# An eight-core attention and expert kernel: another written-out order, one value step per group, experts by row halves

## The chip, the cores and the metric

The kernel runs on all 8 NeuronCores of one Trainium2 chip. A core has five engines that matter here: TensorE (PE in the profile, with its weight loads as PEld), VectorE (DVE), ScalarE (ACT), GpSimd (POOL) and SyncE (SP), which issues DMAs. Each engine runs its own instructions strictly in the order in which the program wrote them, and waits on semaphores that the others raise. The metric is the device time in microseconds of the slowest of the eight cores.

## The reference, cut to what matters

For x of 4 x 512 x 128 and a context of 4 x 154 x 128, with 16 heads of 8 and 8 experts of width 512 (all in float32):

```python
x = layernorm(x + attention(x, context, masked keys))      # layer 0, 154 keys
x = layernorm(x + attention(x, x, causal))                 # layer 1, 512 keys
x = layernorm(x + attention(x, context))                   # layer 2, 154 keys
p = softmax(x @ router_w + router_b)
top_w, top_i = top_k(p, 2); top_w = softmax(top_w)         # combine: T x 8, two non-zeros a row
h  = gelu(einsum('td,edf->etf', x, w1) + b1)               # every expert for every row
eo = einsum('etf,efd->etd', h, w2) + b2
x = layernorm(x + einsum('etd,te->td', eo, combine))
```

Every expert is computed for every row, so the expert layer has no data-dependent work.

## The kernel before, in words

**Division of the work.** A pair of cores has one batch entry; each core owns 256 of its 512 rows (128 even or odd rows from each half), computes layer 0 for all 512, and layers 1, 2 and the experts for its own. No data goes between cores. The attention is cut into six *units* (`UNITS`): units 0 and 1 are layer 0 with 256 rows each, units 2 and 3 are layer 1 with 128 rows (256 and 512 keys), units 4 and 5 are layer 2 with 128 rows. The 16 heads are four *groups* of four (`G`, `GH`).

**The steps of one unit.** `proj` (L1052) projects queries or keys, ACT and DVE split them into two parts, `q stack` and `k stack` (L1066) spread heads over partitions. `a` (L1116) computes scores with rows on partitions, and DVE takes their maxima (L865). `cut` and `max` (L1134) put the maximum into the stacked queries. `b` (L1157, tails L1150, causal mask L1160) computes scores with keys on partitions, ACT takes exp into `probs` (L663). `av` (L1177) multiplies by the values; it is one step per group and chunk of keys, of 8 instructions (4 heads, 2 instructions each), 32 columns of the array wide. Then `o`, `turn` (L1189), `turn back` (L1197), `y` (L1206) with the residual and the statistics on DVE, a power of -0.5 on POOL, and `norm` (L1215) with the transposed rows that the next layer's `proj` reads. `norm` of unit u is thus what unit u+2 waits for. A float32 product is two MATMUL instructions in the trace, one of rounded operands one.

**The expert layer.** `h` is one product of 128 hidden features (L1240), ACT takes gelu (L696), and `out` (L1257) multiplies by the second weights into a PSUM bank, four `out` to an expert. `WORK` lists them: experts 0 and 1 (`EARLY`) for 128 rows at a time, experts 2 to 6 for all 256 rows in one `h`, expert 7 by halves: 44 `h` in all, written to a ring of six places in `probs[0]`. `h` has three PSUM banks of its own (0 to 2), which are also the attention's, so `first_product` waits, at its first step, for the last `a` and the last `b` of the attention. Each `out` is emitted 5 or more `h` behind. DVE adds share times result for each expert and row half (L1005), adds the product of the shares and b2 (L1011), and forms the last layernorm in the order of `ADDED`, with POOL's power at L781 and two stores by SP (L589).

**What sets the order.** `schedule()` builds the list `ORDER` when the program is made: a list scheduler with costs by engine (`work_of`), ranks (`UNIT_RANK`, `STAGE_RANK` and others) and the state of the PSUM banks and buffers. Every engine walks `ORDER` and emits its part of each step, so one list sets the order of all engines. Groups are taken in the order 0, 1, 2, 3. Jobs such as `proj`, `q stack`, `k stack`, `v`, `max`, `turn`, `y`, `norm` and `logits` share two PSUM banks in strict turn (`JOB_BANKS`, `take_job_bank`), `a` and `b` have two each, `av` two, by the parity of the unit.

**Products of zeros.** PE starts with 8 products of a zeroed tile (`WARM_UP`, L1277, bf16, 512 columns); after the projection of unit 0's queries it does 12 more (`KEEP_WARM`).

**Context keys.** 154 keys stand in 160 places; `a` and its maxima run over all 160 of each head (`n_keys`), so over 480 or 320 columns.

## Time and profile before

| | us |
|---|---|
| median of 3 runs | 172.54 |
| the three runs | 172.67, 172.54, 170.92 |
| the profiled execution's own time | 172.78 |
| its span, slowest core (core 1) | 170.8 |
| spans of all eight cores | 163.6 to 170.8 |
| PE, DVE, ACT, POOL busy on core 1 | 152.2, 98.6, 84.7, 29.7 |

The span runs from the first to the last instruction of a core; about 2 us of the device time lie around it. A busy PE is not PE at its peak: the ends of matmuls are modelled and hold their latency, so what one step costs PE is read from the distance between the starts of neighbouring rows. PEclk, or the last but two of the columns of a table by windows, is the granted clock of TensorE as a share of 2.4 GHz: 1.00 is 2.4 GHz, 0.50 is 1.2 GHz. What lies ahead of the first record of the clock is shown as 1.00.

### The profile page before, as it was taken

The numbers are of one execution on the slowest core, as the hardware profiler recorded it, in microseconds if no ns is written. First come the engines' busy times: TensorE is split into PE (matmuls) and PEld (weight loads), VectorE is DVE, ScalarE is ACT, GpSimd is POOL, SyncE is SP. The second block draws the span as 40 slices with busy tenths as digits, with TensorE's granted clock in tenths as the row PEclk, the third lists the DMA queues.
The fourth block names the chain that finished last, engine by engine and source line by source line (L and its number), as shares of the span: only waits on it lengthen the run. The fifth ranks groups of instructions, "written<-read, shape, count | busy, mean of one in ns | idle before, by whom it ended". The sixth has DMA issues, their size and how long they took to land.

```text
span 170.8 us, 3356 instructions; the slowest of 8 cores (163.6 to 170.8 us)
## 1 busy us (share of the span) xinstructions
PE 152.2 (89%) x1210; PEld 113.0 (66%) x1210; DVE 98.6 (58%) x327; ACT 84.7 (50%) x191; POOL 29.7 (17%) x46
## 2 busy tenths in 40 slices
PE   7897889997889759799999999889999979999990
PEld 2455765564755439667687776556775969998980
DVE  6966984887549974759872128527614434331244
ACT  3327485362893615845346643440436447644540
POOL 8940800002000212000000300300123143000002
PEclk9999999999999996999999999995555599999999
DMA  4479999300000000000000000000000000000001
GB/s 91 119 140 292 329 284 280 104 8 2 0 0 4 0 0 0 2 4 0 0 4 0 4 0 0 4 0 0 0 4 0 0 4 4 0 0 4 0 0 31
DMA packets 4657, 7.33 MB, mean 43 GB/s; under 512 B 665, under 2 KB 2082, under 8 KB 4642
## 3 DMA queue, kind: packets, MB, share of 16 engines
q1 hardware_dynamic: 4496, 7.10, 15.1%
q8 instruction: 10, 0.16, 0.4%
q14 instruction: 5, 0.04, 0.1%
q10 hardware_dynamic: 146, 0.02, 0.1%
HBM read 6.99 MB, written 0.13 MB: 42 GB/s over the span
## 4 chain that ended last, share of the span: by engine, by line
PE 71%; DVE 10%; ACT 9%; issue 4%; DMA 3%; POOL 1%; SPq 0%; POOLq 0%; DVEq 0%; ACTq 0%
PE bank L1177 11%; PE bank L1157 11%; PE bank L1240 9%; PE bank L1116 9%; PE bank L1257 8%; PE bank L1066 5%; DMA x_t<-in_x_t 3%; PE bank L1052 2%; PE bank L1277 2%; PE bank L1160 2%; ACT probs L663 2%; PE bank L1206 2%; PE bank L1123 2%; PE bank L1134 2%; DVE k_self L851 2%
## 5 line engine op out<-in xcount | busy, mean ns | idle before, releaser
L663 ACT ACTIVATE probs<-bank 128x512 f32<-128x512 f32 (+1 forms) x64 | 33.2, 531 | 37.3 <-PE bank L1160 17.5
L865 DVE TENSOR_REDUCE neg_max<-bank 128x2 f32<-128x320 f32 (+3 forms) x64 | 37.0, 602 | 14.1 <-PE bank L1116 11.9
L696 ACT ACTIVATE probs<-bank,cols 128x128 f32<-128x128 f32 (+1 forms) x44 | 17.8, 415 | 13.5 <-PE bank L1240 13.0
L1240 PE MATMUL bank<-x_t,w 128*128 128x128 f32 (+1 forms) x88 | 22.3, 345 | 0.0
L1257 PE MATMUL bank<-w,probs 128*128 128x128 f32 x128 | 21.6, 283 | 0.0
L1257 PEld LDWEIGHTS bank<-w,probs 128*128 128x128 f32 x128 | 19.7, 198 | 1.2 <-ACT probs L696 0.2
L1177 PE MATMUL bank<-probs,v_ctx 128*32 128x256 f32 (+1 forms) x256 | 18.2, 376 | 0.7 <-ACT probs L663 0.7
L751 POOL TENSOR_TENSOR rstd<-var_eps,minus_half 128x1 f32<-128x1 f32 (+1 forms) x6 | 3.6, 601 | 81.5 <-DVE var_eps L929 81.5
L1157 PE MATMUL bank<-q_stack,k_self 128*128 128x128 f32 x96 | 16.6, 295 | 1.2 <-DVE q_stack L888 1.2
L1116 PE MATMUL bank<-k_ctx,q_stack 128*128 128x480 f32 (+2 forms) x48 | 15.2, 382 | 0.8 <-DVE neg_max L865 0.5
L1157 PEld LDWEIGHTS bank<-q_stack,k_self 128*128 128x128 f32 x96 | 14.3, 205 | 2.5 <-DVE q_stack L888 1.5
L1240 PEld LDWEIGHTS bank<-x_t,w 128*128 128x128 f32 x88 | 14.3, 208 | 1.1 <-issue 0.8
L1157 PE MATMUL bank<-q_stack,k_ctx 128*128 128x256 f32 (+1 forms) x64 | 14.4, 335 | 0.4 <-ACT probs L663 0.4
L1157 PEld LDWEIGHTS bank<-q_stack,k_ctx 128*128 128x128 f32 x64 | 10.7, 224 | 3.9 <-DVE q_stack L888 1.9
L1005 DVE SCALAR_TENSOR_TENSOR acc<-bank,share,acc 128x128 f32<-128x128 f32 x14 | 4.4, 347 | 14.0 <-PE bank L1257 13.8
L1116 PEld LDWEIGHTS bank<-k_ctx,q_stack 128*128 128x128 f32 x48 | 8.7, 201 | 4.7 <-issue 2.2
L1116 PE MATMUL bank<-k_self,q_stack 128*128 128x512 f32 x24 | 11.1, 480 | 0.2 <-DVE neg_max L865 0.2
L888 DVE TENSOR_TENSOR q_stack<-bank,q_stack 128x128 fp32r<-128x128 f32 (+1 forms) x24 | 7.9, 329 | 5.6 <-PE bank L1134 5.5
L1160 PE MATMUL bank<-causal,ident 128*128 128x256 bf16 x32 | 9.5, 298 | 0.0
L1066 PE MATMUL bank<-q_parts,select_q 128*128 128x128 f32 (+1 forms) x48 | 7.1, 285 | 2.5 <-DVE q_parts L835 1.4
L1177 PEld LDWEIGHTS bank<-probs,v_ctx 128*32 128x32 f32 x256 | 5.8, 118 | 4.9 <-issue 1.5
L1134 PE MATMUL bank<-ident_r,max_parts 128*128 128x128 f32 x32 | 8.6, 308 | 0.3
(132 smaller groups left out, 231.2 us busy)
## 6 DMA issues: line engine op xcount, KB each, us to landing
w<-in_e_w SPq DMA_DIRECT2D x1, 2048.0 KB, 12.5
rows<-in_rows SPq DMA_DIRECT2D x1, 704.0 KB, 8.5
w<-in_w SPq DMA_DIRECT2D x1, 512.0 KB, 9.2
consts<-in_consts SPq DMA_DIRECT2D x1, 327.0 KB, 5.1
w<-in_w SPq DMA_DIRECT2D x2, 128.0 KB, 2.8
x_t<-in_x_t SPq DMA_DIRECT2D x2, 128.0 KB, 4.7
x<-in_x SPq DMA_DIRECT2D x1, 256.0 KB, 6.6
masks<-in_masks SPq DMA_DIRECT2D x1, 256.0 KB, 9.5
```

Source lines behind the costliest of these rows:

```text
L663: act.activation(probs[slot % PROB_SLOTS][:, at:at + wide], bank[B_BANKS[nth_b[step[1:]] % 2]][:, 0:wide], ACT.Exp, scale=SCALE).then_inc( ...
L696: act.activation(hidden[:, i % RING, rows_of], bank[H_BANKS[i % len(H_BANKS)]][:, rows_of], ACT.Gelu, bias=cols[:, 5 * NL + n:5 * NL + n + ...
L865: dve.tensor_reduce(to, src, AX.X, ALU.max, negate=True).then_inc(done["a_taken"], 1)
L888: dve.tensor_tensor(q, job(step)[:, 0:ROWS[u]], q.bitcast(F32), ALU.add).then_inc(done["max_added"], 1)
L1066: last = pe.matmul(to, select[what, half][:, g, :], p[:, half, :], start=i == 0 and half == 0, stop=half == 1 and not masked, skip_group_c ...
L1116: last = pe.matmul(dst[:, at:at + heads * nk], q_stack[u][:, g, t * P:(t + 1) * P], key_rows(u)[:, g, j:j + heads, 0:nk], start=at == 0, s ...
L1134: last = pe.matmul(dst[:, t * P:(t + 1) * P], max_parts[NTH["cut", u, g] % CUT_SLOTS][:, t, :], ident_r[:, :], start=True, stop=True)
L1157: last = pe.matmul(to, key_rows(u)[:, g, j, c * P:(c + 1) * P], q_stack[u][:, g, :], start=i == 0 and c == 0, stop=not masked, skip_group_ ...
L1160: last = pe.matmul(dst[:, (i + 1) * wide - 2 * P:(i + 1) * wide], ident16[:, :], causal[:, 2 * P:], start=False, stop=True, skip_group_che ...
L1177: last = pe.matmul(bank[AV_BANKS[u % 2]][strip(j), m * nq:(m + 1) * nq], v_of(u, c)[:, GH * g + j, :], slot[:, at:at + nq], start=g == 0 a ...
L1240: pe.matmul(bank[H_BANKS[i % len(H_BANKS)]][:, rows_of], w1[:, n // FC, (n % FC) * P:(n % FC + 1) * P], x_t[NL][:, rows_of], start=True, s ...
L1257: last = pe.matmul(bank[out_bank(e, t)][:, t * P:(t + 1) * P], hidden[:, i % RING, t * P:(t + 1) * P], w2[:, n, :], start=c == 0 and t == ...
```

## The change

- `schedule()`, its costs and ranks are gone. `ORDER` is parsed from a written-out text of 322 steps. Groups of a unit are taken in another order (unit 0: 0, 3, 1, 2), parts of `k stack` too, so waits that named the first or last item of a group now name the one that comes first or last in the list.
- `av` is one step per group: all its chunks of keys follow each other (24 steps for 56). It has one PSUM bank (4), so the first of a unit waits for the unit before to be copied out.
- The experts: a step `h.t.e` is four products of 128 hidden features for one half t of the rows, into one job bank, and four gelu; `out.t.e` is the four products of that expert; `acc.t.e` is DVE's addition. There are 16 of each. Half 0 starts once `norm` of unit 4 is done, in the middle of unit 5's attention; four experts of half 0 share bank 5 (`PARK`). `hidden` has its own buffer for experts 0 to 3 and lies over `v_self` for 4 to 7; `probs` is free of it. The product of shares and b2 becomes the first term of the sum.
- The 12 products of zeros after the first projection are gone; the first 8 stay.
- `n_keys` of the context is 154: 462 or 308 columns in `a` and its maxima.

```diff
 def n_keys(u):
-    return KEY_TILES[u] * P if LAYER[u] == 1 else KCTX
+    return KEY_TILES[u] * P if LAYER[u] == 1 else CTX
...
-A_BANKS, B_BANKS, AV_BANKS, JOB_BANKS = (0, 1), (2, 3), (4, 5), (6, 7)
-H_BANKS, OUT_BANKS, B2_BANK = (0, 1, 2), (4, 3, 5, 6), 7
+A_BANKS, B_BANKS, AV_BANK, JOB_BANKS = (0, 1), (2, 3), 4, (6, 7)
+EARLY_OUT_BANK, PARK, SPIN_BANK = 5, 4, 5
+OUT_BANKS = (0, 1, 2, 3, 4, 5)
...
-ORDER = schedule()
+ORDER_TEXT = """
+proj.k.ctx0 proj.q.0 k_stack.ctx0.1 q_stack.0.1 k_stack.ctx0.0 a.0.3.1 q_stack.0.0 a.0.2.1 proj.q.1 a.0.0.0 v.ctx0
...
+b.3.3.3 b.3.2.3 cut.4.1 a.4.3.0 a.4.2.1 max.4.1 b.4.0.0 av.3.2 cut.4.3 cut.4.2 max.4.2 b.4.0.1 av.3.3 o.3 max.4.3
+b.4.1.0 b.4.2.0 av.4.0 b.4.1.1 turn.3 b.4.3.0 b.4.2.1 av.4.1 turn_back.3 b.4.3.1 av.4.2 y.3 av.4.3 o.4 turn.4
+turn_back.4 norm.3 y.4 proj.q.5 norm.4 q_stack.5.0 h.0.1 a.5.2.0 a.5.1.0 h.0.2 a.5.2.1 a.5.3.0 a.5.0.1 h.0.0 cut.5.2
+a.5.0.0 h.0.3 cut.5.0 a.5.1.1 a.5.3.1 max.5.0 out.0.2 max.5.2 logits.0 b.5.0.0 b.5.2.0 cut.5.3 out.0.3 cut.5.1 max.5.3
+out.0.1 b.5.0.1 top_two.0 max.5.1 b.5.3.0 b.5.2.1 av.5.0 b.5.3.1 b.5.1.0 share.0 out.0.0 share_turn.0 b.5.1.1 b2.0
+h.0.4 acc.0.0 acc.0.1 av.5.1 av.5.2 acc.0.2 acc.0.3 av.5.3 o.5 h.0.6 turn.5 out.0.4 turn_back.5 h.0.7 y.5 out.0.6
+h.0.5 norm.5 out.0.7 out.0.5 h.1.1 acc.0.4 h.1.5 acc.0.5 acc.0.6 acc.0.7 end.0 logits.1 out.1.1 h.1.2 last.0 out.1.5
+h.1.4 top_two.1 h.1.0 out.1.2 share.1 h.1.3 share_turn.1 out.1.4 out.1.0 b2.1 h.1.6 acc.1.0 acc.1.1 h.1.7 acc.1.2
+out.1.3 out.1.6 acc.1.3 acc.1.4 acc.1.5 out.1.7 acc.1.6 acc.1.7 end.1 last.1
+"""
...
                 def gelu(step):
-                    i = step[1]
-                    n, which = WORK[i]
...
+                    _, t, e = step
+                    wait(act, "h_ready", step)
+                    if t == 0:
+                        wait(act, "av_done", ("av", UNITS - 3, G - 1))
+                    else:
+                        wait(act, "out_ready", ("out", 0, e))
+                    for c in range(FC):
+                        n = FC * e + c
+                        last = act.activation(hidden[e][:, c, :], job(step)[:, c * P:(c + 1) * P], ACT.Gelu,
+                                              bias=cols[:, 5 * NL + n:5 * NL + n + 1])
+                    last.then_inc(done["h_kept"], 1)
...
                 def times_v(step):
-                    _, u, g, c = step
+                    _, u, g = step
...
+                    wait(pe, "p_ready", ("b", u, g, len(b_items(u)) - 1))
+                    if g == 0:
+                        for key in key_sets(u):
+                            wait(pe, "v_kept", ("v", key))
+                        if u:
+                            wait(pe, "o_kept", ("o", u - 1))
+                    for c in range(chunks(u)):
+                        for j in range(GH):
...
                 def first_product(step):
...
+                    _, t, e = step
+                    if t == 0:
                         pe.wait_ge(expert_in, 16 * 2)
...
+                    wait(pe, "xt_kept", ("norm", UNITS - 2 + t))
+                    dst = take_job_bank(pe, step)
+                    for c in range(FC):
+                        last = pe.matmul(dst[:, c * P:(c + 1) * P], w1[:, e, c * P:(c + 1) * P], x_t[NL][:, P * t:P * (t + 1)],
+                                         start=True, stop=True)
+                    last.then_inc(done["h_ready"], 1)
...
                 def second_product(step):
...
+                    wait(pe, "h_kept", ("h", t, e))
+                    if t == 0 and e >= PARK:
+                        wait(pe, "acc_done", ("acc", 0, PARK - 1))
+                    if t == 1 and e < len(OUT_BANKS):
...
+                        wait(pe, "acc_done", ("acc", 0, E - 1))
+                    elif t == 1:
+                        wait(pe, "acc_done", ("acc", 1, e - len(OUT_BANKS)))
+                    for c in range(FC):
+                        last = pe.matmul(out_at(t, e), hidden[e][:, c, :], w2[:, FC * e + c, :], start=c == 0,
+                                         stop=c == FC - 1)
+                    last.then_inc(done["out_ready"], 1)
...
-                    if step == ("proj", "q", 0):
-                        spin(KEEP_WARM)
```

## Rows read from the trace of the kernel before

**Rows 1.** Spans and mean granted clock, two of the eight cores.

```profile
core 1: 170.8 us, clock 0.928
...
core 3: 165.6 us, clock 0.983
```

**Rows 2.** The page's 40 slices of core 1, in tenths: PE and granted clock.

```profile
PE   7897889997889759799999999889999979999990
...
PEclk9999999999999996999999999995555599999999
```

**Rows 3.** Windows, core 3: length, PE, PEld, DVE, ACT, POOL busy, clock, DMA.

```profile
12.00:42.00 30.00, 26.90 (x213) 17.89 (x212) 23.53 (x63) 17.02 (x40) 4.80 (x10) 1.00 0.61 192
42.00:64.00 22.00, 17.67 (x127) 11.88 (x127) 16.27 (x58) 12.90 (x34) 2.76 (x7) 1.00 0.00 1
64.00:110.00 46.00, 43.55 (x449) 33.37 (x449) 26.90 (x78) 23.46 (x45) 2.92 (x6) 0.96 0.01 2
110.00:134.00 24.00, 20.59 (x199) 14.30 (x198) 12.69 (x56) 12.19 (x30) 5.75 (x10) 1.00 0.01 1
134.00:161.00 27.00, 26.86 (x195) 25.15 (x194) 8.93 (x36) 15.25 (x38) 2.45 (x3) 1.00 0.00 1
```

**Rows 4.** One of the same windows on core 1.

```profile
110.00:134.00 24.00, 22.74 (x174) 16.41 (x174) 10.17 (x45) 9.94 (x23) 4.49 (x7) 0.61 0.00 1
```

**Rows 5.** Timeline of core 3's PE: norm of units 3 and 5, expert products, the last.

```profile
110.21 0.33 PE L1215 MATMUL bank<-consts,z 128*128 128x128 f32 x1
...
133.25 0.33 PE L1215 MATMUL bank<-consts,z 128*128 128x128 f32 x1 [0.92 <-DVE z L935]
...
137.28 0.39 PE L1257 MATMUL bank<-w,probs 128*128 128x128 f32 x2
137.50 0.60 PE L1240 MATMUL bank<-x_t,w 128*128 128x256 f32 x2
137.94 0.27 PE L1257 MATMUL bank<-w,probs 128*128 128x128 f32 x1
...
159.47 1.50 PE L1257 MATMUL bank<-w,probs 128*128 128x128 f32 x12
```

**Rows 6.** Timeline of core 3's PE: value products alone and in pairs, scores a.

```profile
93.42 0.43 PE L1177 MATMUL bank<-probs,v_self 128*32 128x128 f32 x8
93.77 0.66 PE L1157 MATMUL bank<-q_stack,k_self 128*128 128x128 f32 x4
...
95.00 0.65 PE L1177 MATMUL bank<-probs,v_self 128*32 128x128 f32 x16
95.58 0.66 PE L1157 MATMUL bank<-q_stack,k_self 128*128 128x128 f32 x4
...
105.63 0.38 PE L1116 MATMUL bank<-k_ctx,q_stack 128*128 128x320 f32 x1
105.85 0.22 PE L1150 MATMUL bank<-q_stack,k_tail 128*128 128x128 f32 x1
```

**Rows 7.** Timeline of core 3's VectorE: the last accumulation.

```profile
161.44 0.34 DVE L1005 SCALAR_TENSOR_TENSOR acc<-bank,share,acc 128x128 f32<-128x128 f32 x1
```

**Rows 8.** Groups by form, core 1: gelu of 128 columns, its table load.

```profile
L696 ACT ACTIVATE probs<-bank,cols 128x128 f32<-128x128 f32 x24 | 8.4, 366 | 5.6 <-PE bank L1240 5.1
...
L696 ACT ACT_TABLE_LOAD x1 | 1.3, 1283 | 0.0
```

**Rows 9.** Timeline of core 1's start, PE.

```profile
1.19 3.59 PE L1277 MATMUL bank<-warm 128*128 128x512 bf16 x8 [1.19 <-DVE warm L785]
...
7.08 4.02 PE L1277 MATMUL bank<-warm 128*128 128x512 bf16 x12
10.74 0.54 PE L1066 MATMUL bank<-k_parts_ctx,select_k 128*128 128x160 f32 x2
```

**Rows 10.** Timeline of core 1's start, ScalarE: the second half of select_k.

```profile
7.27 1.28 ACT L614 ACTIVATE select_k<-consts 128x128 fp32r<-128x128 f32 x4 [1.45 <-DMA consts<-in_consts]
```

**Rows 11.** Timeline of core 1's start, VectorE: the parts of the first queries.

```profile
9.39 0.47 DVE L835 SCALAR_TENSOR_TENSOR q_parts<-bank,cols,q_parts 128x256 fp32r<-128x256 f32 x1
```

More of the change, by code:

```diff
@@ L346 @@
-ORDER = schedule()
+           "norm": ("xt_kept",), "logits": ("logits_kept",), "h": ("h_kept",), "share turn": ("share_kept",), "b2": ("b2_added",)}
+ORDER_TEXT = """
+proj.k.ctx0 proj.q.0 k_stack.ctx0.1 q_stack.0.1 k_stack.ctx0.0 a.0.3.1 q_stack.0.0 a.0.2.1 proj.q.1 a.0.0.0 v.ctx0
+a.0.0.1 q_stack.1.0 a.0.0.2 a.0.3.0 a.0.1.2 q_stack.1.1 cut.0.0 a.0.2.2 a.0.3.2 max.0.0 a.1.3.2 a.1.2.2 b.0.0.0
+cut.0.3 a.0.1.1 a.0.2.0 max.0.3 b.0.0.1 a.0.1.0 proj.k.ctx2 a.1.0.2 b.0.3.0 b.0.0.2 a.1.3.0 v.ctx2 b.0.3.1 cut.0.1
@@ new lines @@
+cut.2.1 a.2.0.1 max.2.1 y.1 a.2.0.0 b.2.1.0 v.self0 b.2.2.1 b.2.1.1 norm.1 cut.2.0 max.2.0 a.2.3.0 b.2.0.0
+proj.k.self1 proj.q.3 b.2.0.1 k_stack.self1.0 q_stack.3.0 av.2.0 av.2.1 cut.2.3 a.3.0.3 a.3.0.1 max.2.3 av.2.2 a.3.1.2
+a.3.0.2 b.2.3.0 a.3.0.0 a.3.1.3 b.2.3.1 cut.3.0 a.3.1.1 v.self1 max.3.0 a.3.1.0 av.2.3 o.2 b.3.0.0 cut.3.1 max.3.1
+k_stack.self1.1 b.3.1.0 b.3.0.1 turn.2 a.3.3.2 a.3.3.0 turn_back.2 b.3.1.1 a.3.2.0 y.2 b.3.0.2 a.3.3.3 a.3.2.1 b.3.1.2
+b.3.0.3 a.3.3.1 b.3.1.3 av.3.0 norm.2 cut.3.3 a.3.2.2 max.3.3 a.3.2.3 proj.q.4 av.3.1 cut.3.2 b.3.3.0 max.3.2
@@ L349, with parse @@
+"""
+def parse(token):
+    what, *rest = token.split(".")
+    return (what.replace("_", " "), *(int(r) if r.isdigit() else r for r in rest))
+ORDER = [parse(token) for token in ORDER_TEXT.split()]
 NTH = {}
@@ L983, in shares @@
                                                   ALU.is_equal, ALU.mult))
-                    dve.tensor_tensor(share[:, t, :], chosen[:, t, 0, :], chosen[:, t, 1, :], ALU.add).then_inc(share_ready, 1)
-                do = {"proj": lo_part, "k stack": keep_k, "a": maxima, "cut": cut_max, "max": add_max, "turn": normalise, "y": residual,
-                      "norm": standardise, "logits": keep_logits,
-                      "top two": top_two, "share": shares}
-                for step in ORDER:
-                    if kind(step) in do:
-                        do[kind(step)](step)
@@ L1030, in _ @@
                                              ALU.mult, ALU.add).then_inc(out_done, 1)
+                do = {"proj": lo_part, "k stack": keep_k, "a": maxima, "cut": cut_max, "max": add_max, "turn": normalise, "y": residual,
+                      "norm": standardise, "logits": keep_logits, "top two": top_two, "share": shares, "share turn": keep_share,
+                      "b2": add_b2, "acc": accumulate, "end": last_rows, "last": last_scale}
+                for step in ORDER:
+                    if kind(step) in do:
+                        do[kind(step)](step)
             @block.tensor
@@ L1279, in _, with spin @@
+                def spin(step):
+                    for _ in range(step[1]):
+                        pe.matmul(bank[SPIN_BANK][:, :], warm[:, 0:P], warm[:, :], start=True, stop=True, skip_group_check=True)
                 pe.wait_ge(warm_set, 1)
-                spin(WARM_UP)
+                spin(("spin", WARM_UP))
                 do = {"proj": project, "q stack": stack_q, "k stack": stack_k, "v": values, "a": scores_a, "max": turn_max, "b": scores_b, "av": times_v,
-                      "turn": turn, "turn back": turn_back, "y": output, "norm": turn_rows, "logits": route, "h": first_product, "out": second_product}
+                      "turn": turn, "turn back": turn_back, "y": output, "norm": turn_rows, "logits": route, "h": first_product, "out": second_product, "share turn": turn_share, "b2": share_times_b2, "spin": spin}
```

426 lines of the change are left out of this document (105 added, 321 removed).

## The prediction

> **What bounds the kernel now.** I began with the spans of the cores: core 3 is 5.2 us shorter than core 1, at a higher mean clock [rows 1]. So the time is that of a core on which TensorE's clock fell, and two things have to be forecast: the work, and the clock.
>
> Then the slices of the page [rows 2]: PE is near its full share almost everywhere, and the clock of core 1 is at its lower level (1.2 GHz) in one slice near 65 us and in five from about 115 to 135 us. Then the table by windows on core 3, which had the full clock in the second of these places [rows 3]. In the first 42 us DVE is busy 23.5 of 30 and PE 26.9; from 42 to 64 neither is full (17.7 and 16.3 of 22); from 64 to 110 PE is busy 43.6 of 46. From 110 to 134 PE is busy 20.6 of 24 with ACT and DVE at about half; and from 134 to 161 PE is full (26.9 of 27) while DVE is busy 8.9. The kernel thus ends in 27 us of nothing but expert products, just after 24 us in which unit 5's chain of small steps leaves PE gaps. Core 1 had the clock at 0.61 on average in those 24 us [rows 4].
>
> **The change part by part.** Prices are distances between starts at the full clock. A float32 instruction of 128 columns costs PE 0.11 us, one of 256 columns 0.22 (two from 137.28 to 137.50, two from 137.50 to 137.94) [rows 5]. Cutting `h` into halves of the rows therefore costs PE nothing: 64 products of 128 columns take what 24 of 128 and 20 of 256 took. An `h` or an `out` step of the new list is 8 instructions, 0.88 us.
>
> *Experts in unit 5's gaps.* I count from `norm` of unit 3 to the end. Before, on core 3: from 110.2 to 165.6, 55.4 us [rows 5, 1]. In the new list, between `norm.3` and `norm.5` stand 8 `h` and 6 `out` (14 x 0.88 = 12.3), 47 instructions of 0.11 in `proj`, `q stack`, `max`, `b`, `turn`, `y`, `logits`, b2 and the rest (5.2), 8 `a` of 0.22 (1.8) [rows 6], and the value products of unit 5 (2.0, below): 21.3 us. Gaps remain: two `h` and every other job share two banks in strict turn, and unit 5's last chain (`o`, `turn`, `y`, `norm`) has one expert step beside each of its waits. In these 24 us PE now has 3.4 us idle [rows 3] with almost no such filling; I take 4.3 us with the doubled ScalarE load, so 25.6. After `norm.5` come 2 + 8 + 8 expert steps, 15.8 us, plus 0.6 of small ones, plus 1.3 for the first gelu of half 1, which nothing can cover (four at 0.37 [rows 8] against an `h` of 0.88): 17.7. From the last addition on, 161.44 to 165.6, is 4.2 us [rows 7]; 4.4 with the signal ahead of it. Sum 47.7, so 7.7 us less. But all value products and `b` of unit 4 now stand ahead of `norm.3`, where before 5 of 8 and 3 of 8 came behind it: with the rest of the list counted up, 3.1 us of PE work are moved ahead. **-4.6 us.** Bounds: if the moved work finds gaps and unit 5 leaves none, -7.7 - 4.3 = -12; if every expert step in unit 5's stage only delays the chain (12.3 us put in, none hidden), 0.
>
> *Tables.* Gelu now stands on both sides of unit 5's exps, and `h.0.0` to `h.0.3` come ahead of them: three table loads of 1.28 us for one [rows 8], +2.6 us of ACT. Before, ACT was busy 12.2 us from 110 to 134 [rows 3], with seven gelu (2.6) and one load (1.3) in it, so 8.3 for all else, unit 4's last exps included. New: 32 gelu of half 0 at 0.34 when back to back (0.37 alone, [rows 8]) are 10.9, three loads 3.8, the rest at most 8.3: 23.0 of 25.6 us. It fits, narrowly; the 4.3 us of gaps above are for it, and I add nothing; uncovered it is +2.6. The Trainium skill, "ScalarE: Activation LUTs", section "What ACT_TABLE_LOAD costs", states 1283 ns and a drain of about 1380 ns for each switch. By that the two more would be 5.3 us of ACT. In this trace the load takes 1283 ns with 0.0 us of idle ahead of it, so the sum uses the row.
>
> *Value products in one step.* 8 instructions alone take 0.35 us (93.42 to 93.77), 16 in a row 0.58 (95.00 to 95.58) [rows 6]: 0.22 for each eight, and 0.13 to 0.14 for entering and leaving the 32-column shape. In units 2 to 5 the old list has 30 such stretches, the new one 13. The four or so that unit 5 saves are counted above (2.0 = 8 x 0.215 + 2 x 0.14), so 13 x 0.14 = **-1.8 us**, where PE is the bound [rows 3]. Bounds -1.8 and, if a longer step only delays the `a` or `b` behind it, 0. The one bank for all units costs a wait for `o`, under 1 us, with `a` and `b` beside it; nothing taken, bounds 0 and +2 over five units.
>
> *No zeros after the first projection.* On core 1 the 12 products hold PE until 10.74, while `select_k` is ready at 8.55 and the query parts at 9.86 [rows 9 to 11]. `k stack` can go at 8.6, but the first `q stack` waits until 9.9: the first `a` comes 1 to 2 us earlier. I take **-1.5 us**; bounds -2.1 (10.74 - 8.6) and, if the clock stays low behind the gap, a loss, which is a rival below. The clock at the start is seen in the products of zeros themselves: the first 8 take 3.59 us, 0.45 each, the 12 take 4.02 us, 0.33 each [rows 9]; so it rose to 2.4 GHz among the 12, where the column still shows 1.00. The Trainium skill, "TensorE: Matmul & The Clock Gate", section "What's actually happening", says that the lower clock is the default and that activity releases it. This speaks against taking the 12 away, and the trace agrees with it as far as it goes.
>
> *The order of the rest, and 154 for 160 columns.* Units 0 to 4 interleave differently, with two groups' scores in flight and `v` and `k` of the later context earlier. On core 3 the shown gaps of PE from 12 to 110 us are 3.1 + 4.3 + 2.4 = 9.8 us [rows 3]. Fewer columns save DVE some 0.02 us in each of 64 maxima, 1 us at most. All gaps gone is -9.8; as many more, from an in-order engine stopped at a step that comes too early, +9.8. Nearest is the window 42 to 64, where both engines have room; half its gap and a little of DVE's: **-2.5 us**.
>
> *The clock.* The low stretch starts on core 1 where PE has few and waiting instructions, after 112 us, and ends when expert products come. In the new list `h.0.1` stands right behind `q_stack.5.0`, so this place is full of expert products. I take the whole difference between cores 1 and 3, **-5.2 us**; bounds 0 and, with the low slice near 65 us gone too, -6.5.
>
> **Sum**: -4.6 - 1.8 - 1.5 - 2.5 - 5.2 = -15.6. From the profiled execution's 172.8 (span 170.8 and 2.0 around it) that is 157.2; it stands 0.2 above the median of the runs. Forecast **157.0**.
>
> **The rivals.**
> 1. *The low clock comes back on one core.* Eight cores must all escape, and the time is the slowest one's. For it: core 3 met the same place in the same order and kept 1.00 [rows 3, 4], so it is partly chance. Against: the place is filled. 157.0 + 5.2 = 162.
> 2. *Job banks and tables bind the last stage.* An `h` holds a job bank for 0.88 + 0.2 + 4 x 0.34 = 2.4 us, and 14 other jobs from `norm.3` on take the same two banks in turn. If each waits some 0.4 us more, +5.6, and the tables add 2.6: 165. Against: ACT has 2.6 us to spare by the sum above, and more if unit 4's part is taken off.
> 3. *The early stages gain more.* -8 instead of -2.5 of the 9.8 us of gaps: 151.5. For it: the first 64 us have more gaps than PE's record shows, as its latency counts as busy.
> 4. *The low clock holds from 8 us to the dense causal attention* (slower than before). Without the 12 products nothing raises it. PE has some 42 us of work in that stretch of 55 us. The low stretch of core 1 cost 5.2 us in about 20, 0.26 per us; at this rate the price is 14. At most it is the doubled 42 us, 84, less the 53 of the stretch, 31. The middle, 23, gives 180. It decides from a loss of more than 15.6 us.
> 5. *The new order only moves the gaps* (the change is no gain in time): the moved 3.1 us and 9.8 of new stalls take back what the experts give; 172.
>
> **How the numbers follow.** Chances: forecast 0.50 (its own range 153 to 160), rival 1 0.17, rival 2 0.10, rival 3 0.12, rival 4 0.07, rival 5 0.04. The range runs from 149 (rival 3 with a little more) to 167 (above rivals 1 and 2), and leaves out rivals 4 and 5 and the edges. A measurement of this kernel can tell about 1% from no change. Faster by over 1%: 0.50 + 0.17 + 0.10 + 0.12 = 0.89; within 1%: 0.04; slower: 0.07.
>
> **What would show it.** Right: the last product of `out` at 151 us or earlier; PE full from about 105 us to there; fewer than 18 us between `norm` of unit 5 and that product; no core with a low clock beyond 100 us; `k stack` starting at 8.6 us; 3 gelu table loads. Wrong: PE idle under gelu or a table load between the norms of units 3 and 5 (rival 2); the granted clock at its lower level until 40 us or later (rival 4); the norms of units 0 and 1, at which the windows of [rows 3] are cut, not earlier than at 42 and 64 us (the order gained nothing there).

## The result, and the profile after

| | us |
|---|---|
| before, median of 4 runs | 172.56 (170.92 to 172.67) |
| after, median of 4 runs | 161.73 (160.90 to 165.81) |
| ratio, 95% interval | 0.938, 0.927 to 0.950 |
| the profiled execution after, its span (core 2) | 161.01, 159.0 |

The change takes some 11 us, 5 to 7% by the interval. The forecast was 157.0. The 165.81 was taken in a slower state into which some executions of every kernel here fall; without it the median after is 161.01, and the experiments below are compared with that. Spans and mean clocks of three cores after; they answer to [rows 1]:

```profile
core 1: 156.4 us, clock 0.956
core 2: 159.0 us, clock 0.968
core 3: 156.3 us, clock 0.956
```

The spread over the cores is smaller than before. No core has a long late low stretch, but none is free of a low clock either. The page's slices of core 2 answer to [rows 2]:

```profile
PE   6779979999879998899989999965989998989990
...
PEclk9999996999999999999999999996599999999999
```

Each slice is 4 us. PE dips in the 27th and 28th slice (from 103 us), and the clock in the 28th and 29th (from 107 us). Before, the late dip of the clock began at 115 us. The one slice near 65 us in which the clock was low before is gone. The windows of core 3, cut as in [rows 3]:

```profile
12.00:42.00 30.00, 27.88 (x203) 20.13 (x202) 22.68 (x77) 17.84 (x49) 4.80 (x10) 0.93 0.58 174
42.00:64.00 22.00, 20.43 (x162) 14.41 (x163) 16.15 (x45) 12.71 (x27) 3.68 (x9) 1.00 0.00 1
64.00:110.00 46.00, 41.53 (x486) 33.95 (x485) 28.34 (x83) 23.95 (x50) 4.40 (x9) 0.95 0.01 2
110.00:134.00 24.00, 22.91 (x221) 20.89 (x221) 12.44 (x51) 16.62 (x44) 3.06 (x4) 0.96 0.01 2
134.00:152.00 18.00, 17.52 (x149) 16.70 (x148) 8.54 (x35) 10.02 (x37) 3.47 (x5) 1.00 0.02 5
```

PE is busy 20.4 of 22 us from 42 to 64, where it was 17.7. The new hole lies in the third window (41.5 of 46), and core 2's timeline of PE shows it:

```profile
102.48 0.65 PE L1009 MATMUL bank<-probs,v_ctx 128*32 128x128 f32 x16
103.05 0.49 PE L1038 MATMUL bank<-w,o_back 128*128 128x128 f32 x2
103.47 0.65 PE L1009 MATMUL bank<-probs,v_ctx 128*32 128x128 f32 x16
104.61 0.44 PE L1021 MATMUL bank<-consts,o_t 128*128 128x128 f32 x2 [0.49 <-ACT o_t L487]
105.78 0.33 PE L1029 MATMUL bank<-consts,o_tok 128*128 128x128 f32 x1 [0.74 <-DVE o_tok L732]
106.04 0.33 PE L1047 MATMUL bank<-consts,z 128*128 128x128 f32 x1
106.66 0.46 PE L1038 MATMUL bank<-w,o_back 128*128 128x128 f32 x2 [0.29 <-ACT o_back L494]
107.01 0.46 PE L884 MATMUL bank<-x_t,w 128*128 128x128 f32 x2
109.32 0.47 PE L1047 MATMUL bank<-consts,z 128*128 128x128 f32 x1 [1.84 <-DVE z L759]
109.44 1.95 PE L898 MATMUL bank<-q_parts,select_q 128*128 128x128 f32 x8
111.19 2.02 PE L1068 MATMUL bank<-x_t,w 128*128 128x128 f32 x8
```

Unit 4's last value step (103.47) is followed by its `o`, `turn`, `turn back`, `y` and `norm` (L1047 at 109.32), and between them stand only `norm` of unit 3 (106.04) and the projection for unit 5. PE does eight short instructions from 104.61 to 109.32, with idle times of 0.49, 0.74, 0.29 and 1.84 us. Then the clock is low: eight `q stack` instructions take 1.75 us (109.44 to 111.19), 0.22 each and not 0.11. Two windows of core 2:

```profile
104.00:112.00 8.00, 4.63 (x27) 3.76 (x22) 3.00 (x13) 2.48 (x6) 2.92 (x6) 0.80 0.00 0
110.00:134.00 24.00, 23.06 (x211) 21.32 (x211) 11.16 (x46) 15.77 (x40) 2.52 (x3) 0.88 0.01 2
```

A mean of 0.88 over 24 us is 5.8 us at the lower level (1.2 GHz). The low stretch stands on all eight cores, 3.4 to 6.8 us long, and begins at 105.0 to 109.5 us. The expert products bring the higher one back, as forecast; it is not the place that was forecast.

To find where time goes I cut every run at three `norm` steps, as their first transpose starts in PE's timeline. Each row is the slowest core of the run's profile. The experiments below are read by it.

| run | core | start to norm 0 | norm 0 to 3 | norm 3 to 5 | norm 5 to end | span |
|---|---|---|---|---|---|---|
| before | 1 | 42.0 | 67.9 | 28.5 | 32.4 | 170.8 |
| after | 2 | 43.9 | 62.1 | 30.1 | 22.8 | 159.0 |
| e1 zeros back | 1 | 43.0 | 62.2 | 29.7 | 22.7 | 157.6 |
| e2 zeros in the gap | 2 | 43.0 | 62.1 | 27.5 | 22.8 | 155.4 |
| e3 experts last | 2 | 43.1 | 62.2 | 28.6 | 41.1 | 174.9 |
| e4 no switch | 7 | 43.5 | 62.2 | 30.5 | 22.8 | 159.0 |
| e5 zeros for experts | 6 | 44.0 | 62.1 | 27.5 | 37.5 | 171.2 |
| e6 before, no zeros | 5 | 42.7 | 69.0 | 26.8 | 32.4 | 170.9 |
| e7 values split | 3 | 42.9 | 67.6 | 30.5 | 22.7 | 163.6 |
| e8 units overlap | 7 | 44.2 | 60.6 | 31.4 | 22.7 | 158.9 |
| e9 160 keys | 5 | 45.2 | 62.2 | 27.5 | 22.8 | 157.8 |
| e10 zeros at both | 7 | 43.7 | 62.2 | 27.5 | 22.8 | 156.2 |
| e11 before, gap filled | 1 | 43.5 | 68.0 | 23.2 | 32.4 | 167.0 |
| e12 products beside | 1 | 43.9 | 62.7 | 30.0 | 22.7 | 159.4 |

### The profile page after: what moved, and what is told of

The parts are those of the page before. It is cut to its first block, busy times and chain, and to the rows that moved or that the text cites. A ratio compares the mean times of both kernels' runs of the same rounds, so it can differ in the third digit from the quotient of the medians.

```text
span 159.0 us, 3442 instructions; the slowest of 8 cores (156.3 to 159.0 us)
## 1 busy us (share of the span) xinstructions
PE 141.1 (89%) x1238; PEld 112.7 (71%) x1238; DVE 100.4 (63%) x329; ACT 86.4 (54%) x213; POOL 29.8 (19%) x46
## 4 chain that ended last, share of the span: by engine, by line
PE 60%; DVE 14%; issue 10%; ACT 7%; DMA 3%; POOL 3%; SPq 1%; POOLq 0%; DVEq 0%
PE bank L1009 10%; PE bank L948 9%; PE bank L989 8%; PE bank L898 7%; PE bank L1068 6%; PE bank L1086 4%; DMA consts<-in_consts 3%; DVE neg_max L689 3%; PE bank L966 2%; PE bank L955 2%; PE bank L1038 2%; PE bank L992 2%; PE bank L884 1%; ACT v_self L517 1%; POOL rstd L573 1%
## 5 line engine op out<-in xcount | busy, mean ns | idle before, releaser
L481 ACT ACTIVATE probs<-bank 128x512 f32<-128x512 f32 (+2 forms) x64 | 32.3, 529 | 25.7 <-PE bank L992 13.4
L689 DVE TENSOR_REDUCE neg_max<-bank 128x2 f32<-128x308 f32 (+3 forms) x64 | 36.2, 593 | 12.3 <-PE bank L948 8.6
L1068 PE MATMUL bank<-x_t,w 128*128 128x128 f32 x128 | 18.6, 297 | 0.2 <-ACT v_self L517 0.2
L1068 PEld LDWEIGHTS bank<-x_t,w 128*128 128x128 f32 x128 | 17.1, 209 | 0.8 <-issue 0.6
L948 PE MATMUL bank<-k_ctx,q_stack 128*128 128x462 f32 (+2 forms) x48 | 16.6, 405 | 0.9 <-DVE neg_max L689 0.6
L989 PE MATMUL bank<-q_stack,k_self 128*128 128x128 f32 x96 | 15.3, 284 | 0.0
L1009 PE MATMUL bank<-probs,v_ctx 128*32 128x256 f32 (+1 forms) x256 | 12.9, 330 | 0.0
L517 ACT ACTIVATE v_self<-bank,cols 128x128 f32<-128x128 f32 x32 | 9.0, 375 | 5.9 <-PE bank L1068 5.9
L517 ACT ACTIVATE hidden_own<-bank,cols 128x128 f32<-128x128 f32 x32 | 9.0, 371 | 5.7 <-PE bank L1068 5.7
L1086 PE MATMUL bank<-w,hidden_own 128*128 128x128 f32 x64 | 8.6, 279 | 0.0
L898 PEld LDWEIGHTS bank<-q_parts,select_q 128*128 128x128 f32 x48 | 7.8, 237 | 1.0 <-DVE q_parts L659 0.8
## 6 DMA issues: line engine op xcount, KB each, us to landing
w<-in_e_w SPq DMA_DIRECT2D x1, 2048.0 KB, 12.3
```

Source lines behind the costliest of these rows:

```text
L481: act.activation(probs[slot % PROB_SLOTS][:, at:at + wide], bank[B_BANKS[nth_b[step[1:]] % 2]][:, 0:wide], ACT.Exp, scale=SCALE).then_inc( ...
L517: last = act.activation(hidden[e][:, c, :], job(step)[:, c * P:(c + 1) * P], ACT.Gelu, bias=cols[:, 5 * NL + n:5 * NL + n + 1])
L689: dve.tensor_reduce(to, src, AX.X, ALU.max, negate=True).then_inc(done["a_taken"], 1)
L898: last = pe.matmul(to, select[what, half][:, g, :], p[:, half, :], start=i == 0 and half == 0, stop=half == 1 and not masked, skip_group_c ...
L948: last = pe.matmul(dst[:, at:at + heads * nk], q_stack[u][:, g, t * P:(t + 1) * P], key_rows(u)[:, g, j:j + heads, 0:nk], start=at == 0, s ...
L989: last = pe.matmul(to, key_rows(u)[:, g, j, c * P:(c + 1) * P], q_stack[u][:, g, :], start=i == 0 and c == 0, stop=not masked, skip_group_ ...
```

## The experiments

After the result my theory was this: all that the forecast says of work is near, and the miss is a low clock of the change's own, which falls in the hole between the value products of unit 4 and `norm` of unit 4. The rivals were the table switches, the missing zeros at the start, and that interleaved experts gain less than thought. "Ratio" is to the kernel before on the same chip, with its 95% interval.

**e1, the zeros at the start put back** into the kernel after (`spin.N` emits N products of zeros of 512 columns):

```diff
-proj.k.ctx0 proj.q.0 k_stack.ctx0.1 ...
+proj.k.ctx0 proj.q.0 spin.12 k_stack.ctx0.1 ...
```

> The changed kernel with the 12 products of zeros put back behind the first projection of queries. My theory: in the changed kernel every core has a low clock from about 9 to 16 us or longer, and that took back the 1.5 us that I gave to the removal. With the zeros back, k stack starts at 8.6 to 10.7 us again, the clock is at its upper level there on most cores, and the norm of unit 0 comes within 1 us of where it is now (42.0 us on core 1, 43.9 on core 2): time within 1 us of the changed kernel's 161. Rival (the removal did give 1.5 us): the time rises by 1.5 us or more. Second rival (the low clock costs more than I think): it falls by 2 us or more.

Measured 160.70, ratio 0.937 (0.926 to 0.947), against 161.01 and 0.938: nothing that can be told. The hole at 105 us keeps its low clock.

**e2, zeros in the hole** (they write to bank 5, which is free there):

```diff
-... av.4.3 o.4 turn.4
-turn_back.4 norm.3 y.4 proj.q.5 norm.4 ...
+... av.4.3 spin.1 o.4 turn.4
+spin.3 turn_back.4 norm.3 y.4 proj.q.5 spin.6 norm.4 ...
```

> The changed kernel with 10 products of zeros in TensorE's idle time between the last value product of unit 4 and the norm of unit 4 (1, 3 and 6 of them). My theory: units 3 and 4 end in two short chains with nothing beside them, PE idles some 3.4 us there (104.0 to 109.3 us on core 2), and this lowers the clock for 6.8 us on every core, which makes the q stack, the first two h and the first a of unit 5 about 3 us longer. The zeros take only idle time and hold the clock: 2.5 to 3.5 us less than the changed kernel, norm 3 to norm 5 some 27 us instead of 30. Rival (the low clock has nothing to do with this gap): it stays at its place and the time is unchanged or up to 1 us longer.

Measured **157.57** (157.35 to 159.28), ratio 0.918 (0.908 to 0.928): 3.4 us less than the kernel after, with ten instructions more. PE's timeline of its core 1:

```profile
103.88 0.81 PE L1105 MATMUL bank<-warm 128*128 128x512 bf16 x3
104.78 0.33 PE L1029 MATMUL bank<-consts,o_tok 128*128 128x128 f32 x1
105.03 0.33 PE L1047 MATMUL bank<-consts,z 128*128 128x128 f32 x1
...
106.30 1.46 PE L1105 MATMUL bank<-warm 128*128 128x512 bf16 x6
108.32 0.33 PE L1047 MATMUL bank<-consts,z 128*128 128x128 f32 x1 [0.56 <-DVE z L759]
108.42 1.08 PE L898 MATMUL bank<-q_parts,select_q 128*128 128x128 f32 x8
109.33 0.88 PE L1068 MATMUL bank<-x_t,w 128*128 128x128 f32 x6
```

The same eight `q stack` now take 0.91 us (108.42 to 109.33), and the window from 105 to 133 us has the clock at 1.00:

```profile
105.00:133.00 28.00, 26.04 (x243) 22.71 (x243) 13.96 (x57) 18.27 (x48) 5.55 (x9) 1.00 0.01 2
```

That holds on all eight cores. The span of the slowest core falls by 3.6 us: norm 3 to 5 goes from 30.1 to 27.5 us, so the clock is 2.6 of it, and the rest is the start on the slowest core (43.0 for 43.9). This low stretch is thus shown as the largest single part of the miss. The Trainium skill, "TensorE: Matmul & The Clock Gate", section "A second HAM failure mode: psum-queue depth-cycling", tells of a kernel in which frequent short idle times of PE between groups of matmuls made the clock oscillate. The trace agrees in so far as the single idle times here were 1.84 us at most, and filling them was enough; the clock fell once here and did not oscillate.

**e3, no experts inside unit 5.** The `h` and `out` of half 0 and its `acc` are moved behind `norm.5`, in an order of the same pattern:

```diff
-... q_stack.5.0 h.0.1 a.5.2.0 a.5.1.0 h.0.2 ...
+... q_stack.5.0 a.5.2.0 a.5.1.0 ...
-... y.5 out.0.6 h.0.5 norm.5 out.0.7 out.0.5 h.1.1 ...
+... y.5 norm.5 h.0.0 h.0.1 out.0.0 h.0.2 out.0.1 ...
```

> The changed kernel with all expert steps of half 0 moved behind the norm of unit 5, everything else of the order as it is. My theory: interleaving them with unit 5 is where most of the gain of the last stage comes from. 14 expert steps of 0.88 us (12.3 us) go behind norm 5, unit 5's own chain shrinks by less than that, as it has its waits: norm 3 to norm 5 some 19 to 21 us instead of 30, and the time 4 to 7 us longer than the changed kernel (about 166). If the low clock returns as before in unit 5, another 3 to 5 us. Rival (the interleaving gives nothing, expert steps only delay the chain): the time within 1 us of the changed kernel.

Measured 176.34, ratio 1.022 (1.013 to 1.031): 15.3 us more than after, where 4 to 7 was expected, and 3 to 5 more if the low clock returned. It did, and the expectation still missed. Windows of its core 0:

```profile
104.00:134.00 30.00, 20.58 (x125) 15.37 (x126) 13.64 (x60) 6.46 (x16) 5.92 (x10) 0.63 0.00 1
134.00:154.00 20.00, 19.03 (x147) 18.78 (x147) 2.89 (x9) 12.84 (x42) 0.65 (x2) 0.87 0.00 1
```

Norm 3 to 5 is hardly shorter without the experts (28.6 us), and the clock is low for most of it (0.63). Behind norm 5 the slowest core of the table is not like the others: cores 2 and 3 had a mean granted clock of 0.81 from 142 us on and took 41.1 us there, the other six 37.7 to 38.8. Two readings: the clock makes up most of the 15 us, or the work stood in idle time and has lost its place. e5 was made for that.

**e5, e3 with zeros in the places of the experts:**

```diff
-... q_stack.5.0 h.0.1 a.5.2.0 a.5.1.0 h.0.2 ...
+... q_stack.5.0 spin.2 a.5.2.0 a.5.1.0 spin.2 ...
```

> The kernel with half 0 of the experts moved behind the norm of unit 5 (176.3 us, 15 more than the changed kernel), with products of zeros in TensorE's idle time: 10 in the gap at the end of unit 4 as before, and two (0.43 us) in each of the 14 places in which an expert step of 0.88 us stood. It tells how much of those 15 us is the clock and how much is work that stood in idle time. My theory after that run (most of it is the clock, low there for 20 to 30 us on every core, on four of them again among the experts): the clock stays up, norm 3 to norm 5 takes 20 to 23 us, and the time is 161 to 164. Rival (most of it is idle time that nothing fills): 170 or more with the clock up.

Measured 173.19, ratio 1.005 (1.002 to 1.009). The windows of its core 2, which kept the clock:

```profile
104.00:130.00 26.00, 20.91 (x161) 12.24 (x160) 12.97 (x56) 6.30 (x16) 5.50 (x9) 1.00 0.00 1
130.00:150.00 20.00, 17.80 (x156) 17.39 (x155) 3.95 (x15) 12.87 (x42) 1.02 (x3) 1.00 0.00 1
```

Five of the eight cores kept it. So the rival held: the zeros bring back 3.2 of the 15.3 us. From norm 3 to the end at the full clock, core 2 takes 25.0 + 37.5 = 62.5 us here and 27.5 + 22.8 = 50.3 in e2, so the place of the experts is worth 12.2 us. Not all of it is the place: the 14 expert steps are 12.3 us of PE work by the price of [rows 5], but behind norm 5 they lengthen the stage by 14.7 (37.5 for 22.8). The other 2.4 are waits of this order itself, such as 1.2 us for its first gelu. Between norm 3 and norm 5 the same 14 steps add only 2.5 us to what the zeros in their places leave (27.5 for 25.0).

**e4, no table switches.** Experts 0 to 3 of half 0 go through exp in place of gelu, so that unit 5's exps need no load. Its results are therefore other values:

```diff
-bias=..., ACT.Gelu
+bias=..., ACT.Exp if t == 0 and e < E // 2 else ACT.Gelu
```

> The changed kernel with exp in place of gelu for experts 0 to 3 of half 0 (their hidden values are thus other values), so that ScalarE loads the gelu table once instead of three times. My forecast took the two more loads of 1.28 us as hidden. By that the time is unchanged within 0.5 us. Rival (the loads are on the path): 1.3 to 2.6 us less, with norm 3 to norm 5 shorter by that.

Measured 161.00, ratio 0.936 (0.928 to 0.944), norm 3 to 5 30.5 (30.1 after): no gain. ScalarE's timeline of the kernel after, core 2, shows the three loads:

```profile
112.13 1.28 ACT L517 ACT_TABLE_LOAD   x1
113.43 1.14 ACT L517 ACTIVATE hidden_own<-bank,cols 128x128 f32<-128x128 f32 x4
...
119.85 1.28 ACT L481 ACT_TABLE_LOAD   x1
121.14 1.09 ACT L481 ACTIVATE probs<-bank 128x512 f32<-128x512 f32 x2
...
127.17 1.28 ACT L517 ACT_TABLE_LOAD   x1
```

The next function begins 1.30 us after a load begins (112.13 to 113.43), so this trace shows no further time behind a load. e4 was run with the late low clock in place; whether the loads stand on the path once that is gone, as in e2, was not tried.

**e6, the kernel before without its 12 products of zeros:**

```diff
-KEEP_WARM = 12
+KEEP_WARM = 0
```

> The kernel before with the 12 products of zeros left out and nothing else changed. My forecast gave this part -1.5 us. Putting them back into the changed kernel moved it by less than its spread, so the theory now is 0: k stack starts at 8.6 us, the clock is low until 15 us or later on most cores and takes it back, the norm of unit 0 stays at 41 to 43 us, time within 1 us of the kernel before. Rival (the forecast's step): 1.5 us less, norm 0 at 40.5. Rival (the clock stays low until 20 us or later): 2 us or more longer.

Measured 173.09, ratio 1.004 (1.001 to 1.007). `k stack` starts at 8.51 us and not at 10.74, and norm 0 comes at 42.7 on the slowest core (42.0 with the zeros). The 2 us are given back at the low clock: 0.53 in the window from 10 to 20 us of its slowest core, where core 1 of the kernel before had 1.00. (With the zeros the clock fell too on some cores: on 2, 4, 5 and 7 of the kernel before at 12 us, for 7 to 10 us.) The term of -1.5 is 0 in both kernels, or a small loss here (0.1 to 0.7% by the interval).

**e7 and e12, the value steps.** e7 puts a product of zeros of 128 columns between the chunks of a value step in units 2 to 4, at 20 places. e12 is its control: the same 20 products behind the steps.

```diff
 for c in range(chunks(u)):
+    if c and 2 <= u <= 4:
+        pe.matmul(bank[SPIN_BANK][:, 0:P], warm[:, 0:P], warm[:, 0:P], ...)
     for j in range(GH):
```

```diff
 last.then_inc(done["av_done"], 1)
+for _ in range(chunks(u) - 1 if 2 <= u <= 4 else 0):
+    pe.matmul(bank[SPIN_BANK][:, 0:P], warm[:, 0:P], warm[:, 0:P], ...)
```

> The changed kernel with one small product of zeros (128 columns, bf16) between the chunks of each value step of units 2 to 4: 20 places. It undoes what putting a group's value products in one step gave TensorE. By the forecast's price each costs 0.14 us for leaving and entering the 32-column shape and some 0.06 to 0.11 for itself: +4 us in all where TensorE is the bound, the norm of unit 4 some 3 to 4 us later. Rival (the shape switch costs nothing, the 0.14 was latency): +1 to 2 us. Rival (TensorE is not the bound there): 0.

> The control of e7_values_split: the same 20 products of zeros of 128 columns in units 2 to 4, but behind the value step instead of between its chunks, so that PE leaves the 32-column shape no more often than in the kernel after. In e7 the norm of unit 3 came 5.4 us later than in the kernel after (median of the cores 110.2 against 104.6), which is 0.27 us for each split where the rows of before gave 0.14 for the change of shape. Theory A (the change of shape is what costs, and the product itself its 128 columns at 2.4 GHz, 0.05 us): norm of unit 3 at 105.6, 1.0 later than after, so a split costs 0.22. Theory B (the change of shape costs 0.14 as in the sum, and the small product 0.13): norm of unit 3 at 107.2. Theory C (the products themselves are all of it, and the value steps in one piece gain nothing): 110. The time: A 162 to 163, B 164, C 165.6, with the late low clock as in the kernel after.

e7 measured 165.62, ratio 0.962 (0.955 to 0.970), 4.6 us more than the kernel after where 4 was expected; e12 161.30, ratio 0.937 (0.931 to 0.942). The same value step in the timelines of core 3's PE, in e7:

```profile
97.88 0.43 PE L1011 MATMUL bank<-probs,v_self 128*32 128x128 f32 x8
98.24 0.23 PE L1008 MATMUL bank<-warm 128*128 128x128 bf16 x1
98.40 0.43 PE L1011 MATMUL bank<-probs,v_self 128*32 128x128 f32 x8
...
99.79 0.33 PE L966 MATMUL bank<-ident_r,max_parts 128*128 128x128 f32 x1
```

and in e12:

```profile
96.60 1.08 PE L1009 MATMUL bank<-probs,v_self 128*32 128x128 f32 x32
97.61 0.34 PE L1014 MATMUL bank<-warm 128*128 128x128 bf16 x3
97.76 0.30 PE L966 MATMUL bank<-ident_r,max_parts 128*128 128x128 f32 x1
```

Split, the step takes 1.91 us (97.88 to 99.79). In one piece it takes 1.01, and the three products behind it 0.15. That is 0.25 us for each return from the 128-column to the 32-column shape, where the prediction took 0.14. In the table, norm 0 to 3 says nearly the same: (67.6 - 62.7) / 20 = 0.24 or 0.25. The norm of unit 3 came at 105.5 (median of the cores of e12), so theory A held there; its time, 162 to 163, was 1 us too high.

**e8, another order around the ends of units 3 and 4:** `norm.3` ahead of unit 4's `turn`, four `a` of unit 5 ahead of `norm.4`, and nine products of zeros.

```diff
-... av.4.3 o.4 turn.4 turn_back.4 norm.3 y.4 proj.q.5 norm.4 q_stack.5.0 h.0.1 ...
+... av.4.3 o.4 spin.2 norm.3 turn.4 spin.1 proj.q.5 turn_back.4 spin.3 q_stack.5.0 y.4 spin.3
+a.5.2.0 a.5.1.0 a.5.2.1 a.5.3.0 norm.4 a.5.0.1 h.0.1 ...
```

> The changed kernel with another order from the copy of unit 3's output to the fourth expert step: unit 3's last chain starts earlier, with unit 4's exps and value products beside it, and unit 4's last chain stands beside the projection, the stack and the maxima of unit 5; with 9 products of zeros in the idle time that is left. My theory: the gap at the ends of units 3 and 4 costs idle time besides the clock. The stack of unit 5 starts some 3 us earlier, the clock stays up, and the time is 1 to 2 us under the version with zeros in the gap (157.6), so 155.5 to 156.5. Rival (TensorE's work is the bound once the clock is up, the chains are covered anyway): the same as that version, 157.6. Rival (the maxima delay the norm of unit 4, and with it every expert step): 1 us or more above it.

Measured 160.82, ratio 0.934 (0.928 to 0.941). The expectation missed. Its third rival is one part of what the rows show, on core 3's PE:

```profile
109.21 0.86 PE L948 MATMUL bank<-k_ctx,q_stack 128*128 128x308 f32 x2 [0.48 <-DVE neg_max L689]
110.89 0.33 PE L1047 MATMUL bank<-consts,z 128*128 128x128 f32 x1 [0.82 <-DVE z L759]
```

The four `a` need DVE's maxima, and DVE then does unit 4's statistics later: `norm` of unit 3 comes 1.4 us sooner than in the kernel after (median of the cores), that of unit 4 2.3 us later, and with it every expert step. The other part is the clock, which the nine zeros did not hold: it fell at 111 us for 3.4 us on six of the eight cores. The two that kept it (4 and 5) end at 155.7 and 155.9, 113.4 us behind norm 0 where e2 has 112.4, so the order by itself costs 1.0 us; on the others norm 3 to 5 is 1.3 to 1.7 longer (31.4 to 31.8 for 30.1).

**e9 and e10** start from e2: e9 with 160 columns a head, e10 with the 12 products of zeros after the first projection as well.

```diff
-    return KEY_TILES[u] * P if LAYER[u] == 1 else CTX
+    return KEY_TILES[u] * P if LAYER[u] == 1 else KCTX
```

> The kernel of e2_zeros_gap (157.6 us, ratio 0.918 to before) with 160 instead of 154 columns for each head of a context unit in `a` and its maxima, so that nothing but the six columns a head differs. In the profile of before the maxima have 64 DVE instructions in the four context units, and 3 or 2 x 6 = 18 or 12 columns more are some 0.02 us each. Theory of the prediction (the columns are worth little): 0.3 to 1.0 us more, 157.9 to 158.6. Rival, that in the stages where DVE is nearly full (it is busy 9.5 of 11 us from 73 to 84 us, but that is unit 3, which has no context keys) the maxima set the pace: 1.3 us or more, 158.9 and up. Rival, that they never stand on the path: within 0.2 us.

> The kernel of e2_zeros_gap with the 12 products of zeros after the first projection put back as well. In e1 the same 12 alone gave 160.7 beside 161.7 for the kernel after; in e2, core 3 kept the full clock from 10 to 20 us and core 1 had 0.55 there, and their spans are 154.7 and 155.2 us. Theory: the early low clock stands where the loads of the context and the start of the chain leave PE waiting, so the zeros are worth nothing there: 157.2 to 157.9. Rival (the 1 us of e1 is real and adds up): 156.6. Rival (they hold up the first q stack and nothing gives that back): 158.5 or more.

e9 measured 158.88 (ratio 0.923, 0.915 to 0.930), e10 158.53 (0.922, 0.916 to 0.928); both intervals overlap that of e2. The table decides what the times can't: from norm 0 on, e9 and e2 agree within 0.2 us. The columns cost nothing there, and the slowest core of e9 lost its time before norm 0 (45.2). The two cores of e9 and e2 whose clock fell alike (core 2 of each: at 8.8 us, for 10.2) have norm 0 at 42.9 and 43.0, so the columns cost nothing there either. But in e9 the clock was low between 22 and 29 us on four cores, and in e2 on none. Whether the columns bring that about or chance does is open. e10 shows what such a fall costs: windows from 20 to 30 us of its core 0 (span 153.1, norm 0 at 40.7), and then of its core 3 (156.1, 43.8):

```profile
20.00:30.00 10.00, 9.62 (x63) 6.84 (x63) 9.09 (x37) 6.90 (x21) 0.96 (x3) 1.00 0.99 292
...
20.00:30.00 10.00, 9.27 (x53) 8.08 (x53) 8.58 (x35) 4.83 (x17) 1.03 (x3) 0.66 1.00 315
```

With the early zeros two of eight cores keep the full clock to norm 0 and end at 153.1. The others fall at 11 to 22 us, and the time is the slowest one's. Its 158.53 is the number of the third rival, but not its cause: six cores end at 153.1 to 154.9, as the best of e2 (154.6) or sooner, and two end later than the worst of e2 (156.1 and 156.2 for 155.4). What decides which core falls was not tried.

**e11, the clock term by itself:** the kernel before with six single products of zeros in unit 5's idle places.

```diff
+GAPS = {("q stack", 5, 0), ("a", 5, 0, 1), ("av", 4, 3, 0), ("a", 5, 1, 1), ("a", 5, 2, 1), ("turn back", 4)}
...
                     if step == ("proj", "q", 0):
                         spin(KEEP_WARM)
+                    if step in GAPS:
+                        spin(1, AV_BANKS[1])
```

> The kernel before with six single products of zeros (0.22 us each) in PE's idle places between norm of unit 3 and av of unit 5: after `q stack` of unit 5, three of its `a`, one `av` of unit 4 and `turn back` of unit 4. They write a PSUM bank that stands free there. This tries the clock term of the prediction by itself, -5.2 us, on the kernel from which it was read. Theory (the late low clock of before falls because of these idle places, and costs the slowest core 5.2 us): no core has a low clock after 105 us, all spans are near core 3's 165.6 plus at most 1, and the time is 167.5 to 169. Rival (zeros in so few places do not hold it, since the places with small waiting instructions go on to 132 us): a low stretch starts later, at 120 to 130 us, and the time is 171 to 173. Rival (the zeros delay the chain by their 1.3 us and the clock term is smaller than I took it): 170.

Measured 168.99 (168.77 to 169.14), ratio 0.982 (0.976 to 0.988). The window of its core 1, which answers to [rows 4]:

```profile
110.00:134.00 24.00, 21.51 (x211) 14.85 (x211) 13.35 (x60) 12.04 (x29) 5.43 (x9) 1.00 0.01 1
```

The clock is 1.00 on all eight cores there, and norm 3 to 5 falls from 28.5 to 23.2 on core 1: the whole 5.2 us of the term. The time falls by 3.7 only (172.65 to 168.99, beside the kernel before on the same chip), and the spans from 170.8 to 167.0. The time is that of the slowest of eight cores: before, four more cores ended at 170.5 or 170.6, later at the start or near 65 us than core 1, but with 26.9 us in norm 3 to 5, from which only 3.7 could go.

## Why the prediction was right in sign and range, and 4.7 us short

The forecast segments come from its own terms on core 1's cuts. The profiled execution took 161.01 us, 4.0 over the forecast, and is the one that the table cuts.

| segment | forecast | measured (core 2) | difference |
|---|---|---|---|
| start to norm 0 | 42.0 - 1.5 = 40.5 | 43.9 | +3.4 |
| norm 0 to 3 | 67.9 - 1.8 - 2.5 + 3.1 = 66.7 | 62.1 | -4.6 |
| norm 3 to 5 | 25.6 | 30.1 | +4.5 |
| norm 5 to end | 17.7 + 4.4 = 22.1 | 22.8 | +0.7 |

- **The clock, -5.2: the step that failed.** Its size was right on the core from which it was read (e11: 5.3 us in norm 3 to 5), and so was its argument for the place where `h.0.1` stands. In the time of the kernel, which is that of the slowest core, it is worth 3.7 (e11). And the prediction looked only at that place. The text of the order has six steps without filler just ahead, between `av.4.3` and `norm.4`. Before, unit 4's value products and unit 5's scores lay between `norm` of unit 3 and `norm` of unit 4. The low stretch moved there, onto every core, and costs 2.6 us (e2).
- **Experts in unit 5's gaps.** The mechanism was right and is the largest part: 12.2 us against the order of e5, 2.4 of which are that order's own waits. The stage took 27.5 us at the full clock, not 25.6: the gaps left were under-sized by 1.9. The same six steps hold them: in e2's rows norm 3 to norm 4 takes 3.3 us (105.03 to 108.32) with five instructions of 0.11 in it apart from the zeros, so 2.7 us of the stage's gaps stand there, and some 3.5 in the 24.2 us behind it. From norm 5 on, the stage is as counted; the last rows of the kernel after, PE on core 2, answer to [rows 5]:

```profile
136.19 0.33 PE L1047 MATMUL bank<-consts,z 128*128 128x128 f32 x1
136.35 2.26 PE L1086 MATMUL bank<-w,v_self 128*128 128x128 f32 x16
...
152.75 1.95 PE L1086 MATMUL bank<-w,v_self 128*128 128x128 f32 x16
```

  Sixteen products from 152.75 on end near 154.5: 18.3 us behind norm 5, for 17.7, and 4.5 before the end, for 4.4. That is 3.5 us past the 151 that the prediction named.
- **Tables at nothing:** right (e4). ScalarE was busy 18.3 us in e2's 28, less than the 23 that I had added up. By the figure of the Trainium skill, "ScalarE: Activation LUTs", section "What ACT_TABLE_LOAD costs", the two more switches would be 5.3 us of ACT; e4 took them away and gained nothing that can be told.
- **Value products, -1.8: under-sized.** With 0.25 for a return to the shape, 13 stretches are 3.2 us. The prediction read the price within the value step alone, and that holds half of it: 0.13 us. The other half sits in the row ahead of a value step: in e7 the next value product starts 0.16 us after a product of zeros (98.24 to 98.40), where three of them in e12 take 0.05 each.
- **No zeros, -1.5: failed.** It was 0 (e1, e6). `k stack` did start at 8.67 us, as forecast; the lower clock from 10 to 20 us took it back. Rival 4's mechanism is real, but the clock came back before 30 us and not at 55. The other +1.9 of this segment is the spread of the start over the cores (42.0 to 43.9 after, 40.7 to 43.8 in e10).
- **The order of the rest, -2.5: under-sized.** 5.8 us came off norm 0 to 3 although 3.1 us of work were moved into it: 8.9 in all, of which 3.2 are value products by the price above. Of the 5.7 that are left, 1.4 are the clock again, in the slice near 65 us that the prediction set among its bounds and not in its sum. e6, the kernel before without its early zeros, shows it, since its cores differ in this place. Windows of its cores 0, 3 and 5:

```profile
62.00:72.00 10.00, 7.10 (x66) 5.94 (x64) 7.41 (x23) 6.26 (x11) 1.63 (x3) 1.00 0.00 1
...
62.00:72.00 10.00, 7.66 (x59) 6.38 (x58) 6.26 (x22) 4.75 (x9) 1.62 (x3) 0.83 0.00 1
...
62.00:72.00 10.00, 8.41 (x56) 7.16 (x55) 5.22 (x20) 4.11 (x8) 1.62 (x3) 0.66 0.00 1
```

  With 1.00, 0.83 and 0.66 there, norm 0 to 3 takes 66.6, 67.9 and 69.0 us. The kernel before had one such slice on core 1, as in the second row, and the kernel after has none on any core. Why it is gone was not tried. About 4.3 us are then left for the order, of 6.7 us of gaps that [rows 3] show from 42 to 110 us. Norm 1 came at 63.4 on core 2 and 61.7 on core 3 (64 before); norm 0 was not earlier, which the prediction had listed as a sign against it, and that was the zeros' term. The six columns cost nothing from norm 0 on (e9). Which part of the new order fills which gap was not tried apart.
- **Rivals.** Rival 1 has the right time (162) and the right sort of cause, on all cores instead of one and at another place. Of rival 2 the tables are out by e4. Its job banks were not tried by themselves; all the gaps that e2 leaves behind `norm` of unit 4 are 3.5 us, less than the 5.6 that this rival adds. Rival 3 named 8 us for the early stages, and its time did not come. Rival 5 is out.

With the late clock level in both kernels, the change is worth 168.99 - 157.57 = 11.4 us, of which 1.4 are the slice near 65 us; the prediction's terms without the clock were 10.4. That they nearly meet is in part luck, as the table shows: +3.4 and -4.6 cancel.

The fastest kernel of this study is e2, the change with ten products of zeros more: 157.57 us.
